# Gates carried with the routed rows of an expert stage, and rows gathered by adding in the time mix

**Profiler page.** How to read it: one execution, slowest core, us unless ns; L and a number is a source line. 1 busy time by engine, 2 the same in 40 slices (tenths; PEclk the granted TensorE clock), 3 DMA queues, 4 the chain that set the end, 5 groups by cost and what they waited for, 6 DMA issues and landing times. The chain is left out here.

```text
span 2246.4 us, 32147 instructions
## 1 busy us (share of the span) xinstructions
PE 1978.6 (88%) x11554; PEld 1695.3 (75%) x11554; DVE 1388.3 (62%) x2584; ACT 930.4 (41%) x1690; POOL 283.6 (13%) x241
## 2 busy tenths in 40 slices
PE   8999999995799999994664618998999999999999
PEld 5799998994799999993443406776788888888887
DVE  7557666665566766746999747887354453444442
ACT  4655555542223233225765636663322323323221
POOL 0010012244222222206332000000000000000000
PEclk9999999995899999997876859999999999999999
DMA  3399211113322222113121021341300000000000
GB/s 98 118 378 411 72 36 46 46 67 113 112 85 81 80 84 80 43 42 116 57 75 38 38 95 36 116 159 50 116 20 1 19 19 0 19 19 0 19 10 11
DMA packets 78626, 169.80 MB, mean 76 GB/s; under 512 B 7424, under 2 KB 41088, under 8 KB 78336
## 3 DMA queue, kind: packets, MB, share of 16 engines
q1 hardware_dynamic: 58624, 127.61, 15.8%
q0 software_dynamic: 9248, 30.42, 4.2%
q10 hardware_dynamic: 10640, 10.27, 1.4%
HBM read 95.66 MB, written 84.15 MB: 80 GB/s over the span
## 5 line engine op out<-in xcount | busy, mean ns | idle before, releaser
L1493 ACT ACTIVATE h<-bank,b1s 128x256 f32<-128x256 f32 x280 | 129.2, 475 | 297.1 <-PE bank L1347 241.8
L2464 ACT ACTIVATE gq<-bank,scl 128x512 f32<-128x512 f32 x128 | 88.3, 690 | 360.2 <-PE bank L2515 359.4
L2514 PE MATMUL bank<-hAh,ffn_h 128*128 128x512 f32 x512 | 202.7, 396 | 0.7 <-DVE gq L2392 0.7
L2514 PE MATMUL bank<-hBh,ffn_h 128*128 128x512 f32 x512 | 201.7, 394 | 0.0
L2515 PE MATMUL bank<-hAl,ffn_h 128*128 128x512 f32 x512 | 199.4, 389 | 0.0
L2515 PE MATMUL bank<-hBl,ffn_h 128*128 128x512 f32 x512 | 199.3, 389 | 0.0
L863 ACT ACTIVATE L<-bank 128x512 f32<-128x512 f32 x160 | 95.2, 596 | 152.0 <-PE bank L1118 151.3
L514 DVE TENSOR_TENSOR st<-st,bank 128x256 f32<-128x256 f32 x224 | 91.2, 419 | 105.7 <-PE bank L1125 104.4
L1118 PE MATMUL bank<-L 128*128 128x128 f32 x768 | 146.8, 280 | 0.0
L1125 PE MATMUL bank<-st,L 128*128 128x128 f32 x896 | 139.3, 282 | 4.7 <-DVE st L514 4.7
L1554 DVE TENSOR_TENSOR hsl<-h,hsh 128x512 fp32r<-128x512 f32 x140 | 136.4, 974 | 4.8
(11 more groups left out here) (419 smaller groups left out, 5543.8 us busy)
## 6 DMA issues: line engine op xcount, KB each, us to landing
z_by_expert<-zero SPq DMA_DIRECT2D x64, 512.0 KB, 14.9
st<-in_w_dram SPq DMA_DIRECT2D x16, 1024.0 KB, 6.5
ckb<-in_ffn_dram POOLq DMA_DIRECT2D x32, 352.0 KB, 3.5
moe_sorted<-yt ACTq DMA_DIRECT2D x37, 256.0 KB, 2.2
xg<-z_by_expert SPq DMA_DIRECT2D x36, 256.0 KB, 2.7
ffn_h<-ffn_copy SPq DMA_DIRECT2D x2, 4096.0 KB, 15.0
IN<-after_time_mix SPq DMA_DIRECT2D x15, 512.0 KB, 5.9
moe_sorted<-zero SPq DMA_DIRECT2D x8, 512.0 KB, 12.8
```

Source lines behind the costliest of these rows:

```text
L1493: nc.scalar.activation(h32[:, m, :], B[m % 4][:, 0:TT], ACT.Gelu_apprx_tanh, bias=b1s[:, e * KH + m:e * KH + m + 1]).then_inc(h_act, 1)
L2464: A_.activation(gq[:, m % 4, :], B[2 + m % 4][:, :], ACT.Gelu, scale=scl[:, off[nm] + m:off[nm] + m + 1]).then_inc(g_act, 1)
L2514: T.matmul(out, w, x[0], start=first, stop=False)
```

**Old kernel.**

| what | value |
|---|---|
| time, median of 3 (lowest to highest) | 2262.72 us (2259.93 to 2266.33) |
| profiled execution, its own time | 2248.27 us |
| its span | 2246.4 us |
| PE, DVE, ACT, POOL busy over the span | 88%, 62%, 41%, 13% |
| last y of the experts written by DVE, start of L1539 | 1008.43 us |
| first gather issued by POOL | 1012.78 us |
| last gather issued by POOL | 1176.62 us |
| POOL's two subtractions at L1664, start and length | 1179.83 us, 5.38 us; 1193.69 us, 5.35 us |
| DVE multiply of L1790 in 1100 to 1200 us, mean (same line at 1262.14 us) | 2617 ns (1.22 us) |
| DVE, first scan L1754 of the time mix | 1059.84 us |
| Table load for the root at the front of the time mix on ACT | 1.28 us |

**Computes.**

```python
x = x + attention(layernorm(x))                        # stage 1
xf = layernorm(x)                                      # stage 2: experts
probs = softmax(xf @ w_router)                         # 8 experts
topk_w, topk_idx = top_k(probs, 2)                     # the gates
h = gelu(xf @ w1[e] + b1[e]); out_e = h @ w2[e] + b2[e]
x = x + sum over the two chosen e of out_e * topk_w
# stage 3: time mix, here on layernorm(x), its own layernorm inside
k, v, r = split(layernorm(z) @ W_tm); each mixed with z shifted by one token
y = wkv(time_decay, time_first, k, v)                  # a scan over the tokens
z = z + r * y
# channel mix: z = z + rr * (square(relu(mixed(layernorm(z) @ W_cm))) @ W_cp)
x = x + z
# stage 4: a dense ffn
```

**Patch.**

- Routing: after each block's two choices, DVE and ACT form exponentials and DVE writes both gates and the first choice beside the normalised row, as three more columns (ZW = 259); the computation of all gates at once at the end is gone.
- Experts: tiles are loaded with the three columns. DVE copies them, finds the row's own gate and multiplies y by it before the store.
- Time mix: POOL's indirect transfers add the two rows onto `x_tok` in SBUF, the second after the first has landed. `x2T` is stored to `sx_d` by SP, and POOL's queue adds the time mix's output to it in DRAM. The high parts of the channel weights are cast by ACT and the low parts subtracted by DVE ahead of the first blocks. The roots become Ln and Exp on ACT, and `low_part` moves to the end of a block's turn.

```diff
+ZW = D + 3
-        Z1 = sb("Z1", [128, NC, 256], to=pz)
+        Z1 = sb("Z1", [128, NC, ZW], to=pz)
...
+            def gates(b):
+                dve.wait_ge(ge_d, b + 1)
+                go(V.tensor_reduce(ge[:, GD], three(ge[:, GA]), AX.X, ALU.add))
+                go(V.reciprocal(ge[:, GF], ge[:, GD]))
+                go(V.tensor_tensor(Z1[:, blk(b), GL], ge[:, GF], ge[:, GS], ALU.mult))
+                go(V.tensor_tensor(Z1[:, blk(b), DG], ge[:, GF], Z1[:, blk(b), GL], ALU.subtract))
...
+            def gate_exponentials(b):
+                act.wait_ge(ge_rdy, b + 1)
+                n = CPB * (NE + 1)
+                A_.activation(ge[:, 0:n], ge[:, 0:n], ACT.Exp).then_inc(ge_d, 1)
...
+            def gate_of(e, t):
+                dve.wait_ge(rg_tk, t + 2)
+                V.scalar_tensor_tensor(sum_g[:, :], raw_g[:, :, WHO - D], float(e - 64), raw_g[:, :, DG - D], ALU.is_equal,
+                                       ALU.mult).then_inc(g_st, 1)
+                dve.wait_ge(g_st, t * 3 + 1)
+                V.tensor_tensor(own_g[:, 1, :], sum_g[:, :], raw_g[:, :, GL - D], ALU.add).then_inc(g_st, 1)
+                dve.wait_ge(g_st, t * 3 + 2)
...
+            def y_gated(n):
+                dve.wait_ge(yb_rdy, n * 2)
+                for j in range(2):
+                    V.tensor_scalar(yt[:, j, :], yt[:, j, :], own_g[:, 0, j:j + 1], None, ALU.mult).then_inc(y_rdy, 1)
...
+            def store_x2(b):
+                sp.wait_ge(xT_cp, b + 1)
+                sp.dma_start(byk(sx_d)[:, :, b * BT:(b + 1) * BT], x2T[:, b % 2, :, :]).then_inc(x2_out[b % 2], 16)
...
+            def gathers(b):
+                for n in range(2):
+                    for c in range(b * CPB, (b + 1) * CPB):
+                        if n == 1:
+                            pool.wait_ge(*landed(c, 0))
+                        elif c >= NG:
+                            pool.wait_ge(*landed(c - NG, 1))
+                        pool.indirect_dma_start(x_tok[:, c, :], None, ym_d, bass.IndirectOffsetOnAxis(sloty[:, c, n:n + 1].bitcast(u32), 0),
+                                                compute_op=ALU.add).then_inc(landed(c, n)[0], 16)
+            def add_to_sum(b):
+                pool.wait_ge(x2_out[b % 2], 16 * (b // 2 + 1))
+                pool.wait_ge(xa_rdy, b + 1)
+                pool.dma_start(byk(sx_d)[:, :, b * BT:(b + 1) * BT], tmp[:, 5, :, :], accum_op=ALU.add).then_inc(sx_out, 16)
+            for b in range(NB - 2):
+                gathers(b)
+            for b in range(NB):
+                add_to_sum(b)
+                if b < 2:
+                    gathers(NB - 2 + b)
...
                 for c in range(b * CPB, (b + 1) * CPB):
-                    dve.wait_ge(*landed(c))
-                    last = V.scalar_tensor_tensor(x_tok[:, c, :], slot(c)[0], gate1[:, c:c + 1], x_tok[:, c, :],
-                                                  ALU.mult, ALU.add)
-                go(last)
-                for c in range(b * CPB, (b + 1) * CPB):
-                    V.scalar_tensor_tensor(x_tok[:, c, :], slot(c)[1], gate2[:, c:c + 1], x_tok[:, c, :],
-                                           ALU.mult, ALU.add).then_inc(x2_rdy, 1)
+                    dve.wait_ge(*landed(c, 1))
                     last = V.bn_stats(st3[:, c, :], x_tok[:, c, :])
...
-                go(V.reciprocal(small[:, R1, cs], small[:, VE1, cs]))
-                go(V.reciprocal(small[:, R2, cs], small[:, VE2, cs]))
...
                 if b >= 1:
-                    dve.wait_ge(xa_out, 32 * b)
+                    dve.wait_ge(xa_out, 16 * b)
+                    dve.wait_ge(sx_out, 16 * b)
...
-                go(V.tensor_tensor(YA, YA, Z2[:, p, :, 1:BT + 1], ALU.add))
-                dve.wait_ge(xT_cp, b + 1)
-                V.tensor_tensor(YX, YA, x2T[:, p, :, :], ALU.add).then_inc(xa_rdy, 1)
+                V.tensor_tensor(YA, YA, Z2[:, p, :, 1:BT + 1], ALU.add).then_inc(xa_rdy, 1)
+            def low_weights(n):
+                dve.wait_ge(cw_hi, n + 1)
+                w = (wcm, wcp)[n]
+                hi, lo = (a[:, :, :].rearrange("p k n -> p (k n)") for a in w)
+                V.tensor_tensor(lo, cst[n], f32(hi), ALU.subtract).then_inc(cw_rdy, 1)
+            projection_weights()
+            low_weights(0)
             variances(0)
             scales(0)
-            projection_weights()
+            low_weights(1)
+            dve.wait_ge(cw_rdy, 2)
+            low_part(0)
             variances(1)
-            low_part(0)
...
             for b in range(NB):
                 sums(b)
-                if b + 1 < NB:
-                    low_part(b + 1)
...
                 result(b)
+                if b + 2 < NB:
+                    low_part(b + 2)
...
+            def high_weights(n):
+                act.wait_ge(cw_ld[n], 16)
+                A_.activation((wcm, wcp)[n][0][:, :, :].rearrange("p k n -> p (k n)"), cst[n], ACT.Copy).then_inc(cw_hi, 1)
...
-                A_.activation(small[:, VE1, cs], small[:, VE1, cs], ACT.Sqrt)
-                A_.activation(small[:, VE2, cs], small[:, VE2, cs], ACT.Sqrt).then_inc(sq_done, 1)
+                A_.activation(small[:, VE1:VE2 + 1, cs], small[:, VE1:VE2 + 1, cs], ACT.Ln).then_inc(lr_d, 1)
+            def roots(b):
+                cs = slice(b * CPB, (b + 1) * CPB)
+                act.wait_ge(lr_d, b + 1)
+                A_.activation(small[:, R1:R2 + 1, cs], small[:, VE1:VE2 + 1, cs], ACT.Exp, scale=-0.5).then_inc(sq_done, 1)
```

More of the change, by code:

```diff
@@ L27 @@
 MIN_TILES = 2
+ZW = D + 3
+DG, GL, WHO = D, D + 1, D + 2
 SW_SIZES = (("nm1T", DS, 2 * DS), ("nm2T", 2 * DS, DS), ("ir2T", 2 * DS, 1), ("ir_b1", 2 * DS, 1), ("b_nm1", 2 * DS, 1), ("b_nm2", DS, 1),
@@ L98, in build @@
         x_tok_d = A["x"].rearrange("o (c p) d -> p (o c) d", p=CH)
-        z1_d = nc.dram_tensor("z1_by_expert", (NE * S, D), fp32, kind="Internal").ap()
+        z1_d = nc.dram_tensor("z1_by_expert", (NE * S, ZW), fp32, kind="Internal").ap()
         ym_d = nc.dram_tensor("moe_sorted", ((MT + 2) * TT, D), fp32, kind="Internal").ap()
@@ L112, in build @@
         sloty = sb("sloty", [128, NC, 2], i32)
-        gate1 = sb("gate1", [128, NC])
-        gate2 = sb("gate2", [128, NC])
         tiles0 = sb("tiles0", [1, NE + 1], i32)
@@ L193, in build @@
         ckb = sb("ckb", [128, 2, CK], i32, to=pa)
-        zero = sb("zero", [128, 4 * D], to=pa)
+        zero = sb("zero", [128, 4 * ZW], to=pa)
+        ge = sb("ge", [128, CPB * NE + 3 * CPB], to=pa)
         B = [bank(f"bank{i}") for i in range(8)]
@@ L222, in build @@
             sem1("x1_ready"))
+        ge_rdy, ge_d = sem1("gate_exponents_ready"), sem1("gate_exponentials_done")
         vq_rdy, ng_rdy, os_rdy, ro_rdy, ro_d, ve_rdy, ve_d, nm_rdy, lg_tk, rk_tk, sn_rdy = (
@@ L260, in _ @@
                 for a in range(a0, a1):
-                    sp.dma_start(v[a], zero[:, :]).then_inc(bulk, 16)
+                    sp.dma_start(v[a], zero[:, 0:v.shape[2]]).then_inc(bulk, 16)
             sp.wait_ge(pp_ps, NC)
@@ L373, in z_rows @@
                 for c in range(b * CPB, (b + 1) * CPB):
-                    last = V.tensor_scalar(Z1[:, c, :], x_tok[:, c, :], mv[:, c, 0:1], small[:, RSTD, c:c + 1],
+                    last = V.tensor_scalar(Z1[:, c, 0:D], x_tok[:, c, :], mv[:, c, 0:1], small[:, RSTD, c:c + 1],
                                            ALU.subtract, ALU.mult)
@@ L625, in choose @@
                 src, m_ = ((LG[:, blk(b), :], M1), (lg2[:, :, :], M2))[n]
+                which = (Z1[:, blk(b), WHO], small[:, UN, blk(b)])[n]
                 go(V.tensor_reduce(small[:, m_, blk(b)], src, AX.X, ALU.max))
+                if n == 1:
+                    V.tensor_tensor(ge[:, GS], small[:, M2, blk(b)], small[:, M1, blk(b)], ALU.subtract).then_inc(ge_rdy, 1)
                 go(V.tensor_tensor(pick[:, :, :], src, bc(small[:, m_, blk(b)]), ALU.is_equal))
                 go(V.scalar_tensor_tensor(pick[:, :, :], pick[:, :, :], -64.0, iota8[:, :, :], ALU.mult, ALU.add))
-                go(V.tensor_reduce(small[:, UN, blk(b)], pick[:, :, :], AX.X, ALU.min))
-                go(V.tensor_tensor(OH[:, blk(b), n, :], pick[:, :, :], bc(small[:, UN, blk(b)]), ALU.is_equal))
+                go(V.tensor_reduce(which, pick[:, :, :], AX.X, ALU.min))
+                go(V.tensor_tensor(OH[:, blk(b), n, :], pick[:, :, :], bc(which), ALU.is_equal))
                 if n == 0:
+                    V.tensor_tensor(three(ge[:, GA]), src, bc(small[:, M1, blk(b)]), ALU.subtract)
                     go(V.scalar_tensor_tensor(lg2[:, :, :], OH[:, blk(b), 0, :], -3e38, LG[:, blk(b), :], ALU.mult, ALU.add))
@@ L634, in choose @@
                     V.tensor_tensor(mask[:, :, :], OH[:, blk(b), 0, :], OH[:, blk(b), 1, :], ALU.add).then_inc(rk_rdy, 1)
+            GA, GS, GD, GF = slice(0, CPB * NE), *(slice(CPB * (NE + n), CPB * (NE + n + 1)) for n in range(3))
+            def gates(b):
[4 more added lines that the diff above has]
```

(139 more changed lines are left out.)

**Predicted.** The prediction took DVE to bound the time mix and PE the experts. Gains of 39 us (35 in six blocks, 4 in the last two) less 9 us of costs gave 30 us: 2233 us, range 2214 to 2257.

**Outcome.** The edit cost 0.59% of the run time.

The kernel took 2279.17 us after the change (2276.12 to 2281.62) against 2263.43 us before (2259.93 to 2266.33): a ratio of 1.0059 with a 95% interval of 1.0043 to 1.0074. It became slower by 16 us, where 30 us less were forecast. The profiled execution after took 2279.06 us, its span is 2277.3 us.

A forecast was written before the change was run, and what follows sets the result against it.

The forecast's parts named there:

- DVE sets the pace of the time mix: Time mix: DVE is the busiest engine, 45.35 of 50 us, against PE 36.26 and ACT 35.68.
- gate multiply-adds: Time mix: the change takes 64 multiply-adds of 482 ns from DVE, 31 us.
- residual addition: Time mix: eight additions of 1.23 us each leave DVE, 10 us.
- the front: Time mix start: weight casts and the second gather's wait for the first put it back by 3 us.
- Six blocks: Time mix: blocks of 34.4 us each become about 28.5 us, six times 5.9, 35 us gained.
- the last two: Time mix: the last two blocks gain 4 us.
- The new wait on the adding transfer at the end: End of the time mix: the adding transfer costs 3 us.
- The routing's small steps: Routing: small gate steps between its blocks cost 2 us.
- Fit into DVE's idle time and cost nothing but about 1 us at the end: Experts: gate steps, 1.5 us for each of 37 tiles, fit beside PE (59.48 of 60 us busy; DVE 39.65).
- such a hold in the time mix: Time mix: POOL's subtractions no longer run beside DVE, whose multiply took 2617 ns in place of 1.22 us; some 8 us.
- The strongest way to the slower side: Time mix: if adding doubles a gather's time, the first three blocks come 30 us later, ending near 2270 us.

**Why the prediction was wrong.**

The main cause of the measured outcome: in the experts the change puts DVE instructions with all inputs in SBUF, above all the multiplication of y, and the small copy and steps on gates behind it, at the end and start of each tile, and at the changes of expert POOL splits the next expert's weights just there. Such an instruction ends only when POOL's current one ends, up to 4.6 us later even for 128x2 elements. PE waited 39.5 us for y, 37.3 of them at six changes of expert, and the stage grew from 448 us (444 in the profiled execution before) to 494.6 us. Of the 46.6 us, 38.7 are idle time of PE, and 7.9 are slower matmuls: the granted clock fell from 2.4 to 1.2 GHz with each wait, for 44 us in all. With POOL's splits left out for five of the seven experts the same kernel took 2238.28 us, 41 us less, while the kernel before with the same edit took 2262.11 us, as before. The DVE-POOL hold follows the place of the inputs: four independent additions of 128x2 elements per tile in the kernel before cost 18 us (1.0081, interval 1.0057 to 1.0104) with both inputs in SBUF and nothing (0.9999) with one in PSUM.

The rule for this is in the Trainium skill, page "SBUF — State Buffer", section "Who interferes with whom": VectorE and GpSimd share a pair of ports as an exclusive lock, not a share of bandwidth; an instruction of VectorE with two SBUF inputs meets a GpSimd instruction that reads SBUF, and one with at most one SBUF input does not, outside the modes that use two ports, which a copy, a cast or a tensor_scalar can enter. The trace agrees: bias additions from a bank kept 0.42 us throughout, a copy of 128x2 took 4.58 us.

Point by point:

- DVE sets the pace of the time mix, and its loss of the gate multiply-adds and of the residual addition comes out: right. The stage fell by 38 us, where 39 less 3 for the front, 36 us, were forecast.
- The terms inside it were off both ways, so it is partly luck that their sum came near. Six blocks took 25.8 us each in place of 34.4 (28.5 forecast), 51 us less, and the last two gave 8 us (4 forecast). The front, from the first gather to the first scan L1754 or L1795, took 67.4 us in place of 47.1, where 3 us more were forecast. The blocks gained more, and the gathers by adding cost more: POOL issued one every 1.86 us in place of 1.25, so that 24 of them take 15 us longer, and DVE waited 9.49 us for ACT's cast of the second weights. How the 20 us divide between the two was not tried.
- The new wait on the adding transfer at the end: 3 us forecast, 2.9 us measured at the hand-over.
- The routing's small steps: 2 us forecast. The first transposes of the experts came at 564 to 574 us in four kernels with the old routing (before and variants of it), and at 578 to 583 us in four with the new, on the mean 10 us later; 6.5 us of that lie after the last residual block's addition. Which step costs it was not tried.
- "Fit into DVE's idle time and cost nothing but about 1 us at the end": said of the gate steps in the experts, this is the step that failed. It put 1.5 us of work against DVE's idle share over 60 us. The work itself was sized well: 1.3 us in a tile without POOL beside it, in 35 tiles, not 37. But most of DVE's idle time lies in one piece, after the last subtraction of a tile, while it waits for the next rows' transposes, and at the changes of expert POOL's 14 us of splitting lie over just that piece. The cost was 47 us, by holds of up to 4.6 us in steps that take 0.16 to 0.35 us alone; the cost at the end, 1 us forecast, was 2.2. The prediction had counted such a hold in the time mix, as a gain (a multiply of DVE at 2617 ns in place of 1.22 us beside POOL's subtractions), and left it out in the experts, where POOL works on the same way.
- The strongest way to the slower side was named as the transfers that add. They did put the front back by 20 us, but the blocks paid for it.

With the multiplication alone moved to ACT the kernel took 2257.61 us (0.9969 of before, 0.9958 to 0.9979), and the stage 470.5 us, so half of the loss was gone. At six changes of expert two of the small gate steps left on DVE were then held in the multiplication's place, 8.3 to 8.8 us together, and PE waited 22.9 us for the split of the next rows that stands behind them. That the remaining half is theirs is argued from this and from the four additions above, as no run moved them too.

Two things stay open: the 10 us in attention and routing, and whether the time mix's front would shorten with fewer of its gathers made by adding. Neither was tried.

**What to carry to other kernels.**

Before work is added to an engine with idle time, look at where the idle time lies and what the neighbour does then: an average of 66% busy said nothing of the changes of expert, where POOL ran beside. Where POOL works on SBUF beside DVE, count each DVE instruction that has only SBUF inputs as lasting until POOL's current instruction ends, however small it is; feed it from PSUM, give it to ACT, or keep it out of those stretches. A row in the trace before showed it already: a subtraction of DVE at 4.99 us where 0.69 is usual, ending 0.55 us behind POOL's.

**What the runs showed of the hardware that was not expected.**

- An addition, a copy or a SCALAR_TENSOR_TENSOR of DVE on 128x2 elements took 4.2 to 4.6 us beside a POOL subtraction of 128x2048 in SBUF; four in a row took 9.19 us, and 0.35 us with one input in PSUM.
- POOL's issue of an indirect transfer of 128 rows of 1 KB mostly took 1.55 us with adding and 0.95 us without (pitch 1.86 and 1.25 us); the means over all of them are 1.91 and 1.08 us.
- Casts of DVE tell the same by their input: beside POOL's work, in the kernel before, a cast of 128x512 from a bank kept 0.69 us, seven times, and one from SBUF took 1.98 us in place of 0.43 five times.
- Rows of 1036 bytes in place of 1024 changed the load of a tile from 2.7 to 2.8 us. Setting such rows to zero, 518 in place of 512 KB at a time, took 16.6 in place of 14.9 us; whether that has a share in the 10 us above was not tried.
